# Norm scales of the queries moved into the softmax, and a new order of loads and rotation, in an eight-core transformer block

### What does this kernel compute?

```python
x = x + 0.5 * ffn(layernorm(x))        # the part the change touches most: "block 0"
x = x + attn(layernorm(x))             # causal attention
x = x + 0.5 * ffn(layernorm(x))        # "block 1", on the last tiles only

def layer(x, ...):                     # ffn = 2 of these; 8 heads of 64, window 64
    q, k, v = split(shift_token(x) @ wqkv)
    q = q / clip(norm(q), 1e-12) * q_scale
    k = k / clip(norm(k), 1e-12) * k_scale
    q, k = rotary_xpos(q, k)           # q*cos + rotate_half(q)*sin, both times a scale per position
    sim = where(mask, -max, 8 * q @ k.T)     # local windows: each 64 queries see 128 keys
    x = x + softmax(sim) @ v @ wo
    ...                                # then a gated MLP
```

### What does the change do?

- The queries are no longer multiplied by their inverse norms. These go to a tile `mxq`; the exponentials of block 0 take them as `scale`, and the negated raw maximum is multiplied with them by one more small reduction (128x4 from 128x4x2). The floor of the norm, 1e-12, is a second column of `nrm` and enters by a maximum; the inversion has two stages of small operations on DVE in place of three.
- `unit` on POOL in block 0 handles the keys only (512 columns).
- POOL computes all of the rotation of tiles 0 and 1; DVE's sine and sum of tile 1 inside the projection stage (behind tiles 11 and 13) go. From tile 4 on POOL's cosine of tile i waits for the sines of tile i-1; before, it waited for the sum of tile i-2 alone. Its cosine comes ahead of the `unit` of tile i+8.
- The queue waits for the rest of the input to land before it issues the mask and the tables. DVE waits for the mask and the rotation tables ahead of the attention stage, not ahead of the projections. The first layer norm of tiles 4 to 15 starts behind DVE's first projected tile; DVE applies it for tiles 4 to 7, POOL for 8 to 15. TensorE's transposes of the second to fourth group come one tile later.
- The mask value becomes -1e25.

```diff
@@ -77,6 +78,7 @@
 GO = (3, 0, 1, 2)
 LN_TILES = (range(4), range(4, NT), [4 * g + j for g in GO for j in range(4)], range(OWN0, NT))
 LN_DONE = (4, NT, 2 * NT, 2 * NT + OWN)
+LN_POOL = range(8, NT)
 def ln_vector(dve, nc, K, S, n):
@@ -92,12 +94,12 @@
     nc.vector.reciprocal(K.rstd[:, cut], K.sd[:, cut]).then_inc(S["ln_rstd"], 1)
-def ln_apply(eng, engine, K, S, n):
+def ln_apply(eng, engine, K, S, n, tiles=None, done="ln_y"):
     eng.wait_ge(S["ln_rstd"], n + 1)
-    for i in LN_TILES[n]:
+    for i in tiles or LN_TILES[n]:
         engine.tensor_scalar(K.y[:, i, :], K.x[:, i, :], K.mv[:, i, 0:1], K.rstd_at(i),
-                             ALU.subtract, ALU.mult).then_inc(S["ln_y"], 1)
+                             ALU.subtract, ALU.mult).then_inc(S[done], 1)
 def ln_scalar(act, nc, K, S, n):
...
@@ -323,7 +327,14 @@
         def unit(engine, i):
-            src = qk[:, i] if which == 0 else ps[:, qk_bank(i):qk_bank(i) + 2].rearrange("p z n -> p (z n)")
+            if which == 0:
+
+                half = qk[:, i, INNER:].rearrange("p (h d) -> p h d", d=DH)
+                engine.tensor_tensor(
+                    half, half, ss[:, i, HEADS:].rearrange("p (h o) -> p h o", o=1).broadcast_to((P, HEADS, DH)),
+                    ALU.mult).then_inc(S["unit"], 1)
+                return
+            src = ps[:, qk_bank(i):qk_bank(i) + 2].rearrange("p z n -> p (z n)")
             engine.tensor_tensor(
                 qk[:, i].rearrange("p (h d) -> p h d", d=DH), src.rearrange("p (h d) -> p h d", d=DH),
                 ss[:, i].rearrange("p (h o) -> p h o", o=1).broadcast_to((P, 2 * HEADS, DH)),
@@ -351,6 +362,7 @@
                 given.load_qkv(sp, S, 0)
                 for g in range(1, NGR):
                     load_x(g)
+                sp.wait_ge(S["x_in"], 16 * (NGR - 1))
                 sp.dma_start(K.valid[:, :], dram["valid"]).then_inc(S["consts"], 16)
                 given.load_tables(sp, S)
                 given.load_wo(sp, S, 0)
@@ -393,9 +405,10 @@
         @block.gpsimd
         def _(pool):
             nc.gpsimd.memset(v[:, 0], 0.0).then_inc(S["v_zero"], 1)
+            nc.gpsimd.memset(nrm[:, :, :, 1], 1e-12).then_inc(S["floor_set"], 1)
             nc.gpsimd.memset(zrow[:, :], 0.0).then_inc(S["z_set"], 1)
             if which == 0:
-                ln_apply(pool, nc.gpsimd, K, S, 1)
+                ln_apply(pool, nc.gpsimd, K, S, 1, LN_POOL, "ln_y_pool")
             for l in range(DEPTH):
                 L = DEPTH * which + l
@@ -427,6 +440,8 @@
                 def cosine(i):
                     pool.wait_ge(S["unit"], TILE_BASE[L] + i + 1)
+                    if which == 0 and i >= 4:
+                        pool.wait_ge(S["sin_part"], 2 * (TILE_BASE[L] + i))
                     past(pool, S["rot"], TILE_BASE[L] + i - 1)
                     if which == 0:
                         nc.gpsimd.tensor_tensor(
@@ -451,18 +466,21 @@
                     cosine(0)
                     sine(nc.gpsimd, 0)
                     cosine(1)
-                    pool.wait_ge(S["cos_part"], TILE_BASE[L] + 1)
-                    pool.wait_ge(S["sin_part"], 2 * TILE_BASE[L] + 2)
-                    nc.gpsimd.tensor_tensor(qk[:, 0], ta[:, 0], tb[:, 0], ALU.add).then_inc(S["rot"], 1)
+                    sine(nc.gpsimd, 1)
+                    for i in range(2):
+                        pool.wait_ge(S["cos_part"], TILE_BASE[L] + i + 1)
+                        pool.wait_ge(S["sin_part"], 2 * (TILE_BASE[L] + i) + 2)
+                        nc.gpsimd.tensor_tensor(qk[:, i], ta[:, i], tb[:, i], ALU.add).then_inc(S["rot"], 1)
+                    cosine(2)
+                    cosine(3)
                     units(1)
                     units(2)
-                    cosine(2)
-                    cosine(3)
-                    pool.wait_ge(S["inv_norm"], NORM_BASE[L] + NGR)
                     for i in range(4, N):
+                        cosine(i)
+                        if i == 4:
+                            pool.wait_ge(S["inv_norm"], NORM_BASE[L] + NGR)
                         if i + 8 < N:
                             unit(nc.gpsimd, i + 8)
-                        cosine(i)
                 else:
                     for i in range(N):
                         cosine(i)
...
@@ -482,8 +500,6 @@
                 ln_apply(dve, nc.vector, K, S, 0)
                 dve.wait_ge(S["x_in"], 16 * (NGR - 1))
                 ln_stats(nc, K, S, LN_TILES[1])
-                ln_vector(dve, nc, K, S, 1)
-                dve.wait_ge(S["consts"], 48)
             else:
                 ln_vector(dve, nc, K, S, 3)
                 ln_apply(dve, nc.vector, K, S, 3)
@@ -513,14 +529,18 @@
                 def invert_norms(g):
                     tiles = slice(GN * g, GN * (g + 1))
+                    dve.wait_ge(S["floor_set"], which + 1)
                     dve.wait_ge(S["norms"], NORM_BASE[L] + g + 1)
                     past(dve, S["inv_norm"], NORM_BASE[L] + g)
-                    nc.vector.tensor_scalar(nrm4[:, :, :], nrm[:, tiles], 1e-12, None,
-                                            ALU.max).then_inc(S["norm_max"], 1)
+                    nc.vector.tensor_reduce(nrm4[:, :, :], nrm[:, tiles], AX_X, ALU.max).then_inc(S["norm_max"], 1)
                     dve.wait_ge(S["norm_max"], NORM_BASE[L] + g + 1)
-                    nc.vector.reciprocal(nrm4[:, :, :], nrm4[:, :, :]).then_inc(S["norm_over"], 1)
-                    dve.wait_ge(S["norm_over"], NORM_BASE[L] + g + 1)
-                    nc.vector.tensor_scalar(ss[:, tiles], nrm4[:, :, :], 1.0, None, ALU.mult).then_inc(S["inv_norm"], 1)
+                    if which == 0:
+                        nc.vector.reciprocal(
+                            mxq[:, tiles, :, 1].rearrange("p i (z b) -> p i z b", z=2),
+                            nrm4[:, :, 0:HEADS].rearrange("p i (b z) -> p i z b", z=2)).then_inc(S["inv_q"], 1)
+                        nc.vector.reciprocal(ss[:, tiles, HEADS:], nrm4[:, :, HEADS:]).then_inc(S["inv_norm"], 1)
+                    else:
+                        nc.vector.reciprocal(ss[:, tiles], nrm4[:, :, :]).then_inc(S["inv_norm"], 1)
                 def unit_and_sine(i):
                     invert_norms(i)
@@ -539,7 +559,8 @@
                         ALU.mult).then_inc(S["qk_out"], 1)
                 dve.wait_ge(S["w_qkv"], 48 * (L + 1))
-                dve.wait_ge(S["rope_in"], 32 * (which + 1))
+                if which == 1:
+                    dve.wait_ge(S["rope_in"], 64)
                 if which == 0:
                     for i in range(N):
@@ -548,10 +569,9 @@
                             sum_squares(i - 1, (i - 1) % 2)
                         if i % G == 1 and i > G:
                             invert_norms(i // G - 1)
-                        if i == 11:
-                            rotate_sine(1)
-                        elif i == 13:
-                            rotate_sum(1)
+                        if i == 0 and l == 0:
+                            ln_vector(dve, nc, K, S, 1)
+                            ln_apply(dve, nc.vector, K, S, 1, range(4, LN_POOL[0]))
                     sum_squares(N - 1, (N - 1) % 2)
                 else:
                     dve.wait_ge(S["scaled"], 3 * (l + 1))
@@ -568,8 +588,17 @@
                         return
                     p = i % 2
                     dve.wait_ge(S["scores"], 2 * (TILE_BASE[L] + i) + z + 1)
-                    nc.vector.tensor_reduce(mx[:, p, 4 * z:4 * z + 4], ps[:, 2 + z].rearrange("p (j k) -> p j k", k=P),
-                                            AX_X, ALU.max, negate=True).then_inc(S["neg_max"], 1)
+                    scores = ps[:, 2 + z].rearrange("p (j k) -> p j k", k=P)
+                    if which == 1:
+                        nc.vector.tensor_reduce(mx[:, p, 4 * z:4 * z + 4], scores,
+                                                AX_X, ALU.max, negate=True).then_inc(S["neg_max"], 1)
+                        return
+                    pair = mxq[:, i, 4 * z:4 * z + 4, :]
+                    nc.vector.tensor_reduce(pair[:, :, 0], scores, AX_X, ALU.max, negate=True).then_inc(S["raw_max"], 1)
+                    dve.wait_ge(S["raw_max"], 2 * (TILE_BASE[L] + i) + z + 1)
+                    dve.wait_ge(S["inv_q"], GROUP_BASE[L] + i // GN + 1)
+                    past(dve, S["exps"], HEADS * (TILE_BASE[L] + i - 2) + 4 * z + 4)
+                    nc.vector.tensor_reduce(mx[:, p, 4 * z:4 * z + 4], pair, AX_X, ALU.mult).then_inc(S["neg_max"], 1)
                 def invert_sums(i):
...
@@ -650,6 +679,9 @@
                     maxima(s + 1, 1)
                 dve.wait_ge(S["const_b"], 2 + which)
+                if which == 0 and l == 0:
+                    dve.wait_ge(S["consts"], 48)
+                    dve.wait_ge(S["rope_in"], 32)
                 for s in range(-1, N):
                     step(s)
                     if s == N - 1 and NP == 2:
...
@@ -755,7 +787,7 @@
                 def root_norms(g):
```

(41 more changed lines are left out.)

### What did one profiled run look like?

The page is one execution under the profiler, slowest core; times in us unless marked ns, Lnnn a source line. Parts: engine busy times, 40 slices in busy tenths (PEclk is TensorE's granted clock), DMA queues, the critical chain, the costliest instruction groups (busy, mean ns, idle before and its releaser), DMA issues. The chain is left out here.

```text
span 840.3 us, 14973 instructions; the slowest of 8 cores (824.9 to 840.3 us)
## 1 busy us (share of the span) xinstructions
PE 686.2 (82%) x5529; PEld 453.1 (54%) x5529; DVE 602.0 (72%) x1124; ACT 464.2 (55%) x1189; POOL 209.6 (25%) x123
## 2 busy tenths in 40 slices
PE   3695688898999579999989378599999996676685
PEld 1242477777554247888856265355555543364363
DVE  2598899986659989999555879677777602763763
ACT  1472577786447357777733134555656684273473
POOL 0476663320004787332000311000000001220210
PEclk9697799999999777888868778889999997888887
DMA  6200422221010012222100220000000000040020
GB/s 184 82 0 1 116 77 77 78 77 39 1 26 0 0 51 77 76 78 77 51 1 1 67 82 0 1 1 1 1 1 1 1 1 1 1 117 19 20 77 10
DMA packets 27016, 33.05 MB, mean 39 GB/s; under 512 B 8424, under 2 KB 15808, under 8 KB 26688
## 3 DMA queue, kind: packets, MB, share of 16 engines
q1 hardware_dynamic: 26944, 32.09, 13.5%
HBM read 11.96 MB, written 0.20 MB: 14 GB/s over the span
## 5 line engine op out<-in xcount | busy, mean ns | idle before, releaser
L1438 DVE TENSOR_REDUCE c_mparts<-c_ps 128x1 f32<-128x512 f32 (+2 forms) x192 | 118.7, 654 | 35.9 <-PE c_ps L1622 20.2
L840 ACT ACTIVATE sS<-ps,mx 128x128 f32<-128x128 f32 x304 | 106.8, 375 | 62.1 <-DVE mx L571 62.1
L1530 ACT ACTIVATE c_pr<-c_ps 128x768 f32<-128x768 f32 (+2 forms) x128 | 93.4, 770 | 55.9 <-PE c_ps L1637 47.9
L336 DVE TENSOR_TENSOR tb<-qk,rs 128x512 f32<-128x512 f32 x60 | 109.0, 1858 | 3.0 <-POOL qk L456 3.0
L937 PE MATMUL ps<-wqkv,sS 128*128 128x512 f32 x152 | 80.5, 661 | 28.9 <-ACT pt L771 19.0
L432 POOL TENSOR_TENSOR ta<-qk,rc 128x1024 f32<-128x1024 f32 x32 | 84.0, 2626 | 79.2 <-DVE qk L506 79.2
L327 POOL TENSOR_TENSOR qk<-qk,ss 128x1024 f32<-128x1024 f32 x32 | 64.7, 2048 | 103.8 <-DVE ss L523 103.8
L1622 PE MATMUL c_ps<-c_kT,c_qmT 128*128 128x512 f32 (+2 forms) x192 | 82.5, 459 | 5.2 <-DVE c_vv L1355 3.0
L1637 PE MATMUL c_ps<-c_qT,c_kT 128*128 128x384 f32 (+2 forms) x256 | 70.4, 361 | 2.6 <-ACT c_qT L1520 1.7
L1003 PE MATMUL ps<-ident,sS 128*128 128x128 f32 x304 | 53.9, 308 | 19.2 <-ACT sS L840 16.4
L571 DVE TENSOR_REDUCE mx<-ps 128x4 f32<-128x512 f32 x76 | 48.6, 680 | 27.5 <-PE ps L989 27.5
(11 more groups left out here) (180 smaller groups left out, 1426.5 us busy)
## 6 DMA issues: line engine op xcount, KB each, us to landing
vs<-v SPq DMA_DIRECT2D x38, 256.0 KB, 2.3
ve<-v SPq DMA_DIRECT2D x76, 128.0 KB, 2.4
wqkv<-in_wqkv SPq DMA_DIRECT2D x4, 768.0 KB, 5.4
w<-in_w SPq DMA_DIRECT2D x4, 341.0 KB
x_tok<-in_x SPq DMA_DIRECT2D x4, 256.0 KB, 9.6
ta<-in_local_mask SPq DMA_DIRECT2D x1, 1024.0 KB, 9.8
rs<-in_rope_s SPq DMA_DIRECT2D x1, 1024.0 KB, 11.7
wo<-in_wo SPq DMA_DIRECT2D x4, 256.0 KB, 5.8
```

The source lines that it names most:

```text
L336: engine.tensor_tensor(tb[:, i % 2, z * INNER:(z + 1) * INNER].rearrange("p (h a d) -> p h a d", a=2, d=DH // 2)[:, :, ::-1, :], half, sin ...
L840: nc.scalar.activation(prob[:, p, s, :], ps[:, 2 + z, j * P:(j + 1) * P], ACT.Exp, bias=mx[:, p, s:s + 1], accum_out=rsum[:, p, s:s + 1]). ...
L1438: nc.vector.tensor_reduce(mparts[:, n % 2, HG * j + h, part:part + 1], ps[:, max_bank(unit), 0:width], AX_X, ALU.max).then_inc(S["c_max"], 1)
L1530: nc.scalar.activation(pr[:, step % 2, 2 * pair:2 * pair + 2, off:], ps[:, 2 * (unit % 2):2 * (unit % 2) + 2, off:QW], ACT.Exp, scale=floa ...
```

### How long did it take before?

| | |
|---|---|
| median of 3 runs (lowest to highest) | 840.98 us (836.37 to 841.57) |
| the profiled execution | 842.31 us; span of the slowest core 840.3 us, of the eight cores 824.9 to 840.3 us |
| busy over the span | PE 82%, DVE 72%, ACT 55%, POOL 25% |
| 75 to 180 us (attention of layer 0, mostly), of 105.0 us | PE 87.6, DVE 99.4, ACT 72.9, POOL 53.7 busy; PEclk 0.92 |
| 262 to 370 us (projection and attention of layer 1), of 108.0 us | PE 91.1, DVE 102.0, ACT 66.3, POOL 69.8 busy; PEclk 0.80 |
| starts of the pair of maxima, layer 1 | 386.32, 393.38, 399.74, 406.56 us |
| POOL's order from 57.19 us, layer 0 | two sines of tile 0 (2.53 us for both), cosine of tile 1 (2.36), sum of tile 0 (2.42), then four `unit` from 64.38 (7.47 for the four) |

### What happened to the run time?

Run time went down by 3.7%.

The changed kernel takes 808.52 us (median of 4 runs), the kernel before 839.69 (median of 4). The ratio is 0.963, with a 95% interval of 0.959 to 0.967: 3.7% faster, some 31 us. One of the four runs, 818.56 us, was in a slower state, in which the cores of one die show a lower granted clock (0.88 to 0.91 against 0.92 to 0.93).

A forecast was written before the change was run, and what follows sets the result against it. The prediction took DVE to set the pace in block 0, busy 99.4 of 105.0 us around the first attention. Its terms, 12 + 17 + 8 + 2 + 2 = 41 us off 841, gave 801 us, range 786 to 820.

The forecast's parts named there:

- the start: Before block 0's projections: rotation tables loaded and waited for later, DVE's first projected piece near 16 instead of 27.96, about 12 us.
- the attention steps: Block 0 attention: later cosine leaves DVE's sines undisturbed, 0.9 us over some nine steps; 8 us in layer 0, 2 in layer 1.
- the sines of tile 1: Projection stages, both layers: tile 1's sines and sum go to POOL, saving DVE 8.5 us a layer as counted, 17 in all.
- the halved multiplications: POOL's halved multiplications in block 0, counted together with freed early steps: about 2 us more.
- The clock in layer 1: Layer 1 attention: at PEclk 0.81 undisturbed steps are 6.36 to 6.82 us apart, TensorE takes over; gain 0 to 4, say 2.
- The strongest way that the prediction saw to the other side: POOL gates attention in both layers, TensorE's clock falls to 0.81 in layer 0 too: 850 us; slower by over 1%: 0.03.

### Why was the prediction right in its sum and wrong in its parts?

The prediction was 801 us, 786 to 820, faster with a chance of 0.93; 808.52 was measured. The direction and size held, but not by the parts that were to give them: the start gave less than forecast, the attention steps nothing, and the gain put down to the sines of tile 1 came from the halved multiplications, which had been priced at 2 us together with the first steps. That these misses nearly cancelled is luck.

The main cause of the measured gain, 839.7 to 808.5 us, is twofold. The first projected tile on DVE starts at 16.8 in place of 25.5 us, and each of the two projection stages is some 10 us shorter because POOL multiplies half as many columns by inverse norms. With the multiplications back at full size, and the queries' norms out of the exponentials, the projections took 60.4 and 59.3 us, against 50.1 and 49.1 with the change and 61.7 and 59.7 before.

**The start, forecast at 12 us: right mechanism, size off.** DVE's first projected tile came 8.7 us earlier. With the old start put back alone, it began at 26.0 us, 9.2 later, and the kernel took 815.1 us, 6.6 more. The 12 was read from the profiled core, which started latest of the eight (27.96 us; the others 24.5 to 26.5).

**Tile 1's sines moved to POOL, forecast at 17 us: the step that failed.** The prediction said that DVE's stall of 8.47 us goes away because its sines of tile 1 leave the projection stage. Putting tile 1 back on DVE left the kernel at 808.7 us, with projections 2.3 and 2.5 us longer. With tile 1 on POOL but the multiplications at full size, the projections were only 1.3 and 0.4 us shorter than before the change. The stall belongs to POOL's multiplications, not to tile 1: with full-size ones the sines of tile 2 were held in its place and took 14.34 us, against 4.04 with the change. The prediction gave the halved multiplications "about 2 more" together with the first steps; they were worth about 10 us a layer. It noticed who was stalled and not for how long POOL would go on.

**The attention steps, forecast at 8 us in layer 0 and 2 in layer 1: wrong, they gave nothing.** The contention was read rightly: two sines of a step fell from 3.46 to 1.28 us once POOL's cosine ran behind them, and with the later cosine alone in the kernel before, an attention stage fell from 103.5 to 90.6 us. But the prediction priced only the extra reduction (0.25 us a step; 6.06 against 5.86 us, 0.20, was measured, 1.7 us a stage) and took the scale of the exponentials as free. With a tensor as scale the exponentials start 0.44 us apart in place of 0.34, eight in a step, and they lie in the circle of scores, maxima, exponentials and transposes that bounds the step. With a constant in its place, which leaves the queries' norms out of the result, steps fell from 6.81 to 6.06 us, a stage from 103.5 to 92.3, and the kernel took 783.5 us: the scale costs 11.2 us a stage. 12.9 gained less 11.2 and 1.7 is zero, and 103.5 us is what an attention stage of layer 0 took before and after. The Trainium skill, on the page ScalarE: Activation LUTs, section "What ACT_TABLE_LOAD costs", states that each operand of one value a partition adds about 93 ns to an ACTIVATE; this trace agrees, with 0.44 against 0.34 us between starts.

**The clock in layer 1.** The prediction let TensorE take over there, from undisturbed steps 6.36 to 6.82 us apart at PEclk 0.81. That was one execution's clock on two cores: over the same attention (305 to 405 us) cores 0 and 1 had 0.80 and 0.78, the other six 0.94 to 0.99. With the later cosine alone in the kernel before, the stage took 90.7 us in layer 1 and 90.6 in layer 0, at 0.97 to 1.00 on cores 0, 3 and 5.

**What it means for the change's first item.** Taking the queries' norms out of POOL's work saves about 10 us a projection and costs 12.9 us an attention stage. The kernel with everything of the change but this took 796.3 us against 808.5; the two intervals of the ratio to the kernel before (0.943 to 0.955 and 0.959 to 0.967) don't meet. Between the two profiled executions the difference was 9.0 of those 12 us, and 6.7 of it lie ahead of the last maxima of layer 1 (medians of the cores); where the rest lies is open. The strongest way that the prediction saw to the other side, POOL as gate and a clock of 0.81 in layer 0, did not come: PEclk there was 0.96 from 65 to 160 us, and POOL waited for DVE at every cosine from tile 4 on.

### What carries over to other kernels?

An operand that turns from a constant into a tensor is not free on ScalarE: count the instructions that carry it, and ask whether they lie in the circle that bounds the step. When DVE is held up by POOL, ask what POOL will do until it stops, and shorten or move that; moving the piece that was held only let the next one be caught, while a cosine placed beside instructions that don't collide gave 23 us for two lines of waiting and a swap. Before a term is built on a clock or on a start time of the profiled core, look at the other cores.

### What did the hardware show that was not expected?

One DVE instruction with two inputs in SBUF waited for a whole row of POOL instructions, not for one. The sine that takes 0.68 us took 13.74 beside eight multiplications in a row (14.93 us), 7.88 beside four (7.47 us, kernel before) and 3.44 in the changed kernel's row of eight short ones (8.04 us, of which 5.15 had passed). The sums of squares, with one input, kept their time beside the same multiplications (1.20 to 1.22 us). The Trainium skill, on the page SBUF — State Buffer, section "Who interferes with whom", states that a DVE instruction with two SBUF inputs contends with a GpSimd instruction that reads SBUF, that the port pair they share is an exclusive lock, and, of DVE's two-port modes, that whoever issues first has it for the whole instruction. By that rule, the trace agrees on which instructions collide; on how long the other waits, the measurement decides: the block ended with the row of back-to-back instructions, some 13 us, and not with the 1.9 us of one. POOL pays little: its cosine took 2.68 us where it collided and 2.36 where not.
